# Two filler products ahead of each row-maximum product in the attention stage of a one-core decoder layer

## Chip, cores and metric

One Trainium2 chip, one of its cores. The metric is the device time of one execution in microseconds (us), median over several executions.

## What is computed

A decoder layer over x of 4 x 512 tokens x 512 channels: x plus a causal attention with ternary weights and 8-bit activations (16 heads of 32), then x plus a state-space block driven by a second input (a recurrence over 512 positions for 512 channels and 16 states), then x plus a mixture of 8 experts of which each token uses 2. The part that matters here is the softmax of the attention:

```python
attn = jnp.einsum('bhsd,bhtd->bhst', q, k) / np.sqrt(D).astype(np.float32)
attn = jnp.where(causal[None, None], attn, NEG_INF)
attn = jax.nn.softmax(attn, axis=-1)
out = jnp.einsum('bhst,bhtd->bhsd', attn, v)
```

## The kernel before

Attention and recurrence run interleaved in one loop of 16 turns (4 batch entries x 4 groups), `it` in the code. A turn takes one group of 4 heads of the attention and one group of 128 channels of the recurrence. It has 16 steps `n`, one for each state of the recurrence. The order of the work on each engine is written out by hand: each engine has its own instruction stream with waits on semaphores, and nothing is planned at run time.

The recurrence in step n: ScalarE writes the decay into a PSUM bank (L754), VectorE or GpSimd makes the drive dBu (L1354, L560), VectorE scans (L1371), GpSimd multiplies by C (L567, hC), and three steps later (LAG) TensorE transposes and adds hC into bank 4 (`accumulate`, L1005).

The attention in a turn has two stages. In the first (steps 0 to 6, `MAX_STEP`) TensorE makes the 16 products for the row maxima, `scores(m)`: 4 heads x 4 query tiles, a product of (qt+1) x 128 columns (L1023) and an added 128-column mask (L1025). VectorE takes the maximum over each row (L1390, mx). The products rotate through three PSUM banks (`ps_max`, banks 1 to 3): product m waits until maximum m-3 is taken, product 0 for the stacked q and k, product 1 until ScalarE has copied V out of bank 2 (L764), product 2 until a head's output has left bank 3. At the start of a turn, ahead of product 0, TensorE makes V (L1068) and the step-size product (L1076, in float32). Into the same stage fall the projections of q and k for the next turn: `project_qk` (L984, four products of 512 columns) in step 2 for q and in step 6 for k, behind that step's row-maximum products in TensorE's stream. VectorE takes them out of bank 0 (L1377 for q, L1383 for k). In step 6 VectorE splits the 16 maxima into two bf16 parts (L1394, L1395), in step 7 TensorE transposes them (L1091) and ScalarE copies them (L782, mT).

In the second stage (steps 8 to 15) TensorE makes the transposed products (L1037) with mask (L1039) and shift by the maxima (L1040), ScalarE the exponentials (L796), TensorE the products with V (`values`, L1050); VectorE divides (L1360, L1361).

`identB` is a 128 x 128 bf16 identity, `xqT` the quantised input, transposed, in bf16; both stay in SBUF through the loop.

Of the kernel before, what the change touches and what calls it, by code (L numbers as in the profile page):

```python
# [20 lines left out]
NB, S, E = 4, 512, 512  # L21
# [50 lines left out]
LAG = 3  # L72
DELTA_STEP = [4, 5, 6, 7, 8]
MT_STEP = 7

NDA, NDB, NBB, NCC, NH, NHC, NPT = 2, 4, 4, 4, 4, 4, 3
Q_PARTS, K_PARTS = (0, 0, 1, 1), (0, 1, 0, 1)
# [35 lines left out]
def decoder_layer(nc, x, ctx_t, w_attn_t, in_w_t, ssm_par, xp_t, dt_w_t, router_t, wg_t, wu_t, wd_t,  # L113
                  k_square, k_sel, k_shift, k_head, k_route, out):
    x_tok = x.rearrange("b (t p) c -> b p t c", p=P)
    with ExitStack() as ctx:
# [15 lines left out]
        def take(name, shape, dt, size):  # L132
            nonlocal o
            t = at(name, o, shape, dt)
            o += size
            return t
# [18 lines left out]
        xqT = take("xqT", [P, KT, TOK], BF16, 16 * KB)  # L155
# [36 lines left out]
        identB = take("identB", [P, P], BF16, 256)  # L192
# [92 lines left out]
        ps_k, ps_v, ps_max = bank[1], bank[2], bank[1:4]  # L285
# [346 lines left out]
        def _(act):  # L632
# [111 lines left out]
            with act.Fori(0, TURNS) as it:  # L744
                b, g = it // NG, it % NG
                for n in range(NST):
# [28 lines left out]
                    if n == K_STEP:  # L775
# [3 lines left out]
                        nc.scalar.activation(parts[:, 0], pT[:, 1], ACT.Copy).then_inc(k_hi, 1)  # L779
                    if n == MT_STEP:  # L780
                        act.wait_ge(mT_ps, it + 1)
# [143 lines left out]
        def _(pe):  # L925
            mm = nc.tensor.matmul
# [55 lines left out]
            def project_qk(w, to, nx, done):  # L982
                for k in range(KT):
                    last = mm(to, wT[:, w, k, bass.ds(nx % NG * P, P)], xqT[:, k, bass.ds(nx // NG * S, S)],  # L984
                              start=k == 0, stop=k == KT - 1)
                last.then_inc(done, 1)
# [9 lines left out]
            with pe.Fori(0, TURNS) as it:  # L996
# [12 lines left out]
                def scores(m):  # L1009

                    hh, qt = m // TB, m % TB
                    if m == 0:
                        pe.wait_ge(k_ev, it + 1)
                        pe.wait_ge(d_q, it * 64 + 64)
                        pe.wait_ge(d_k, it * 64 + 64)
                    elif m == 1:
                        pe.wait_ge(v_ev, it + 1)
                    elif m == 2:
                        pe.wait_ge(o_ev, it * HG + 2)
                    else:  # L1020
                        pe.wait_ge(max_done, it * 16 + m - 2)
                    w = (qt + 1) * P
                    mm(ps_max[m % 3][:, 0:w], q_st[:, it % 2, hh, qt * P:(qt + 1) * P], k_st[:, it % 2, hh, 0:w],  # L1023
                       start=True, stop=False, skip_group_check=True)
                    mm(ps_max[m % 3][:, w - P:w], identB[:], maskQ[:], start=False, stop=True,  # L1025
                       skip_group_check=True).then_inc(s_ps, 1)
# [27 lines left out]
                for n in range(NST):  # L1054
# [16 lines left out]
                    if n == DT_STEP:  # L1071
# [5 lines left out]
                           start=True, stop=True).then_inc(dt_ps, 1)  # L1077
                    for m in MAX_STEP[n]:
                        scores(m)
# [4 lines left out]
                    if n == K_STEP:  # L1084
                        pe.wait_ge(q_ev, it + 2)
                        project_qk(1, ps_misc[:], (it + 1) % TURNS, k_ps)
                    if n == MT_STEP:
                        pe.wait_ge(mhl_done, it + 1)
# [70 lines left out]
            with pe.Fori(0, NB - 1) as b:  # L1159
# [11 lines left out]
               start=True, stop=True).then_inc(r_rank, 1)  # L1171
# [503 lines left out]
```

## Time and profile before

| | |
|---|---|
| runs of the kernel | 1541.43, 1556.96, 1555.96 us; median 1555.96 us |
| profiled execution | 1541.15 us, its span 1539.3 us |
| the loop of 16 turns | from 129 to 1037 us of the span |

All times in the rows are microseconds from the start of the span. In the page, busy shares are of the span. The granted clock of TensorE (PEclk) is given as a share of 2.4 GHz: 1.00 is 2.4 GHz and 0.50 is 1.2 GHz, and a value between them is a stretch with both.

### The profile page before, as it was taken

The numbers are of one execution on the slowest core, as the hardware profiler recorded it, in microseconds if no ns is written. First come the engines' busy times: TensorE is split into PE (matmuls) and PEld (weight loads), VectorE is DVE, ScalarE is ACT, GpSimd is POOL, SyncE is SP. The second block draws the span as 40 slices with busy tenths as digits, with TensorE's granted clock in tenths as the row PEclk, the third lists the DMA queues.
The fourth block names the chain that finished last, engine by engine and source line by source line (L and its number), as shares of the span: only waits on it lengthen the run. The fifth ranks groups of instructions, "written<-read, shape, count | busy, mean of one in ns | idle before, by whom it ended". The sixth has DMA issues, their size and how long they took to land.

```text
span 1539.3 us, 25819 instructions
## 1 busy us (share of the span) xinstructions
PE 1087.9 (71%) x6203; PEld 766.7 (50%) x6257; DVE 928.4 (60%) x1589; ACT 637.2 (41%) x1131; POOL 685.1 (45%) x561
## 2 busy tenths in 40 slices
PE   3675867777867876876876876874752059999990
PEld 1232646655645654764664664662542036666650
DVE  5995575575575577467557567567666633443335
ACT  4564444444444444444434434442444722222210
POOL 0005674675675676576576576570001821111110
PEclk9686677767667778667767767786665579999995
DMA  9805998897987998797996997965324332222218
GB/s 345 272 3 115 192 183 162 194 177 163 181 170 164 183 183 181 184 185 161 177 209 138 175 188 150 178 126 205 136 106 135 151 103 82 82 82 86 86 61 334
DMA packets 139781, 245.79 MB, mean 160 GB/s; under 512 B 15552, under 2 KB 40640, under 8 KB 139760
## 3 DMA queue, kind: packets, MB, share of 16 engines
q1 hardware_dynamic: 131776, 222.72, 63.6%
q0 software_dynamic: 5680, 18.65, 3.3%
q10 hardware_dynamic: 2304, 4.20, 0.7%
q8 instruction: 7, 0.11, 0.0%
q14 instruction: 14, 0.11, 0.0%
HBM read 203.49 MB, written 42.02 MB: 159 GB/s over the span
## 4 chain that ended last, share of the span: by engine, by line
PE 42%; DVE 22%; issue 16%; DMA 6%; ACT 6%; POOL 3%; SPq 2%; DVEq 1%; ACTq 1%; POOLq 0%
PE bank L1050 9%; DVE h L1371 7%; PE bank L1213 5%; PE bank L1195 5%; PE bank L1196 5%; PE bank L1005 4%; DVE mx L1390 3%; DMA Cs<-bc_rows 2%; PE bank L984 2%; PE bank L1037 2%; POOL hC L567 2%; DVE dBu L1354 1%; PE bank L1040 1%; DMA o_r<-pair_y 1%; PE bank L1183 1%
## 5 line engine op out<-in xcount | busy, mean ns | idle before, releaser
L567 POOL TENSOR_TENSOR hC<-h,Cs 128x512 f32<-128x512 f32 x256 | 329.0, 1288 | 296.9 <-DVE h L1371 202.4
L1371 DVE TENSOR_TENSOR_SCAN h<-bank,dBu 128x512 f32<-128x512 f32 x256 | 305.4, 1208 | 10.9 <-POOL dBu L560 10.9
L754 ACT ACTIVATE bank<-delta,negA 128x512 f32 x256 | 176.5, 690 | 265.0 <-DVE h L1371 264.7
L1050 PEld LDWEIGHTS bank<-vf,pT 128*128 128x128 f32 x1280 | 227.6, 252 | 42.5 <-ACT pT L796 23.4
L1050 PE MATMUL bank<-vf,pT 128*128 128x33 f32 x1280 | 230.6, 321 | 20.5 <-ACT pT L796 14.2
L1005 PE MATMUL bank<-identF,hC 128*128 128x128 f32 x1024 | 203.4, 337 | 7.0 <-POOL hC L567 7.0
L796 ACT ACTIVATE pT<-bank,cqk 128x512 f32<-128x512 f32 (+3 forms) x256 | 129.7, 523 | 170.8 <-PE bank L1040 100.3
L560 POOL TENSOR_TENSOR dBu<-du,Bs 128x512 f32<-128x512 f32 x128 | 162.6, 1270 | 29.1 <-DMA Bs<-bc_rows 22.4
L1005 PEld LDWEIGHTS bank<-identF,hC 128*128 128x128 f32 x1024 | 159.6, 189 | 22.4 <-issue 10.4
L1023 PE MATMUL bank<-k_st,q_st 128*128 x256 | 91.5, 384 | 101.8 <-DVE mx L1390 66.6
L1390 DVE TENSOR_REDUCE mx<-bank 128x1 f32<-128x128 f32 (+3 forms) x256 | 111.8, 477 | 59.1 <-PE bank L1025 58.9
L1360 DVE RECIPROCAL rden<-bank 128x4 f32<-128x4 f32 x64 | 11.7, 182 | 218.2 <-PE bank L1050 218.2
L1195 PE MATMUL bank<-wg,e_xT 128*128 x468 | 140.8, 314 | 0.0
L1196 PE MATMUL bank<-wu,e_xT 128*128 x468 | 140.8, 314 | 0.0
L620 POOL DMA_INDIRECT pair_y<-e_y,ids x39 | 37.4, 959 | 221.9 <-DVE e_y L1594 221.9
L1037 PE MATMUL bank<-q_st,k_st 128*128 x256 | 101.3, 396 | 19.5 <-ACT mT L782 19.5
L1023 PEld LDWEIGHTS bank<-k_st,q_st 128*128 x256 | 29.0, 113 | 151.4 <-issue 148.4
L1354 DVE TENSOR_TENSOR dBu<-bank,Bs 128x512 f32<-128x512 f32 x128 | 86.9, 679 | 6.8 <-issue 6.2
L1040 PE MATMUL bank<-mT,shift 128*128 128x384 bf16 (+3 forms) x224 | 84.4, 377 | 0.0
L1213 PE MATMUL bank<-wd,e_aT 128*128 (+1 forms) x351 | 82.2, 379 | 1.3 <-DVE e_aT L1588 1.3
L1583 DVE SCALAR_TENSOR_TENSOR e_a<-bank,e_s 128x352 f32<-128x352 f32 x39 | 20.4, 524 | 99.3 <-ACT e_s L901 99.3
L1183 PE MATMUL bank<-identF,e_x 128*128 128x128 f32 x156 | 24.4, 280 | 69.5 <-issue 68.0
(226 smaller groups left out, 1851.6 us busy)
## 6 DMA issues: line engine op xcount, KB each, us to landing
Bs<-bc_rows SPq DMA_DIRECT2D x256, 256.0 KB, 6.9
Cs<-bc_rows SPq DMA_DIRECT2D x256, 256.0 KB, 7.3
slots_x<-zeros SPq DMA_DIRECT2D x1, 10023.0 KB, 37.5
e_x<-slots_x SPq DMA_DIRECT2D x39, 257.0 KB, 3.2
q_st<-q_parts SPq DMA_DIRECT2D x64, 128.0 KB, 6.1
k_st<-k_parts SPq DMA_DIRECT2D x64, 128.0 KB, 6.7
o_r<-pair_y SPq DMA_DIRECT2D x16, 512.0 KB, 9.8
wg<-in_wg_t SPq DMA_DIRECT2D x8, 704.0 KB, 9.1
```

Of the source, the lines that this page charges most:

```text
L560: nc.gpsimd.tensor_tensor(dBu[:, n % NDB], du[:, c], Bs[n % NBB][:], ALU.mult).then_inc(dBu_pool, 1)
L567: nc.gpsimd.tensor_tensor(hC[:, n % NHC], h[:, n % NH], Cs[n % NCC][:], ALU.mult).then_inc(hC_done, 1)
L754: nc.scalar.activation(ps_dA[(n + 2) % NDA][:], delta[:, nx % 2], ACT.Exp, scale=negA[:, nx % NG, (n + 2) % NST:(n + 2) % NST + 1]).then_i ...
L796: nc.scalar.activation(pT[:, i % NPT, 0:w], ps_sc[i % 2][:, 0:w], ACT.Exp, scale=cqk[:, 0:1]).then_inc(exp_done, 1)
L1005: last = mm(ps_y[:, t * P:(t + 1) * P], hC[:, n % NHC, t * P:(t + 1) * P], identF[:], start=n == 0 and t == 0, stop=n == NST - 1, is_trans ...
L1037: mm(ps_sc[i % 2][:, 0:w], k_st[:, it % 2, hh, kt * P:(kt + 1) * P], q_st[:, it % 2, hh, kt * P:S], start=True, stop=False, skip_group_che ...
L1050: last = mm(ps_o[hh % 2][:, qt * (HD + 1):(qt + 1) * (HD + 1)], pT[:, i % NPT, (qt - kt) * P:(qt - kt + 1) * P], vf[:, kt, hh], start=kt = ...
L1195: mm(bank[1 + c][:, 0:FI], xs, wg16[:, e, part, k], start=first, stop=final)
L1196: last = mm(bank[3 + c][:, 0:FI], xs, wu16[:, e, part, k], start=first, stop=final)
L1213: last = mm(bank[6 + c][:], a, wd16[0:w, e, part, f], start=f == 0 and n_term == 0, stop=f == FK - 1 and n_term == 2)
L1371: v.tensor_tensor_scan(h[:, n % NH], ps_dA[n % NDA][:], dBu[:, n % NDB], 0.0, ALU.mult, ALU.add).then_inc(scan_done, 1)
L1390: v.tensor_reduce(mx[:, qt, hh:hh + 1], ps_max[m % 3][:, 0:(qt + 1) * P], AX, ALU.max).then_inc(max_done, 1)
```

## The change

`scores(m)` gets two further products of 512 columns behind its wait and ahead of the product: the identity is the stationary operand, a slice of `xqT` streams through it, and the result goes into the bank that the product overwrites (its first instruction has start=True). There are 16 turns x 16 products x 2 = 512 such instructions. Waits, banks and the other engines' streams stay as they are.

```diff
 MT_STEP = 7
+WARM = 2
...
                     w = (qt + 1) * P
+                    for k in range(WARM):
+                        mm(ps_max[m % 3][:], identB[:], xqT[:, k, 0:S], start=True, stop=True)
                     mm(ps_max[m % 3][:, 0:w], q_st[:, it % 2, hh, qt * P:(qt + 1) * P], k_st[:, it % 2, hh, 0:w],
                        start=True, stop=False, skip_group_check=True)
```

## Rows read from the trace of the kernel before

**Rows 1.** The page: TensorE's busy slices and granted clock, the chain by engine.
```profile
PE   3675867777867876876876876874752059999990
...
PEclk9686677767667778667767767786665579999995
...
PE 42%; DVE 22%; issue 16%; DMA 6%; ACT 6%; POOL 3%; SPq 2%; DVEq 1%; ACTq 1%; POOLq 0%
```

**Rows 2.** Stretches: the loop, then a turn from 641.4 in four parts, another's last.
```profile
core 0: us, PE busy (x) PEld busy (x) DVE busy (x) ACT busy (x) POOL busy (x), PEclk, DMA share, GB/s
129.00:1037.00 908.00, 685.69 (x4044) 518.28 (x4092) 571.67 (x863) 413.57 (x766) 581.95 (x464) 0.72 0.86 174
...
641.40:653.50 12.10, 7.77 (x41) 4.03 (x40) 6.92 (x11) 6.07 (x12) 5.01 (x4) 0.67 0.64 150
653.50:663.60 10.10, 6.64 (x44) 4.50 (x43) 10.10 (x17) 3.81 (x6) 7.00 (x6) 0.89 0.77 169
663.60:670.90 7.30, 1.91 (x12) 1.07 (x10) 7.23 (x11) 2.44 (x4) 6.75 (x6) 0.66 0.98 190
670.90:699.20 28.30, 27.22 (x166) 23.57 (x169) 12.00 (x18) 13.60 (x26) 17.41 (x15) 0.66 0.87 188
...
560.20:585.00 24.80, 23.39 (x167) 20.23 (x169) 12.11 (x18) 13.49 (x26) 17.17 (x15) 0.79 1.04 221
```

**Rows 3.** Timeline of that turn's start: start, us, engine, line, work, idle before and releaser.
```profile
644.28 0.22 PE L1023 MATMUL bank<-k_st,q_st 128*128 x1
...
646.99 0.39 PE L1023 MATMUL bank<-k_st,q_st 128*128 x1 [2.43 <-ACT vf L764]
647.17 0.31 PE L1025 MATMUL bank<-maskQ,identB 128*128 128x128 bf16 x1
...
647.52 0.42 DVE L1390 TENSOR_REDUCE mx<-bank 128x1 f32<-128x256 f32 x1 [2.64 <-PE bank L1025]
...
647.86 1.21 DVE L1371 TENSOR_TENSOR_SCAN h<-bank,dBu 128x512 f32<-128x512 f32 x1
...
650.56 0.31 PE L1025 MATMUL bank<-maskQ,identB 128*128 128x128 bf16 x1
...
650.84 1.21 DVE L1371 TENSOR_TENSOR_SCAN h<-bank,dBu 128x512 f32<-128x512 f32 x1
651.36 1.89 PE L984 MATMUL bank<-xqT,wT 128*128 x4 [0.49 <-ACT sp_ab L712]
...
653.50 0.69 DVE L1377 TENSOR_TENSOR pT<-bank,scale_row 128x512 f32<-128x512 f32 x1 [1.46 <-PE bank L984]
```

**Rows 4.** Timeline of the same turn, its steps 3 to 7.
```profile
656.17 0.27 PE L1023 MATMUL bank<-k_st,q_st 128*128 x1
656.28 0.22 PE L1025 MATMUL bank<-maskQ,identB 128*128 128x128 bf16 x1
...
661.86 0.33 PE L1023 MATMUL bank<-k_st,q_st 128*128 x1 [1.27 <-DVE mx L1390]
...
662.43 1.21 DVE L1371 TENSOR_TENSOR_SCAN h<-bank,dBu 128x512 f32<-128x512 f32 x1
662.58 0.81 PE L984 MATMUL bank<-xqT,wT 128*128 x3
...
663.56 0.66 DVE L1383 TENSOR_TENSOR pT<-bank,scale_row 128x512 f32<-128x512 f32 x1
...
668.13 0.59 PE L1091 MATMUL bank<-identB,mhl 128*8 128x128 bf16 x4 [4.30 <-DVE mhl L1395]
...
670.85 0.60 PE L1037 MATMUL bank<-q_st,k_st 128*128 x1 [1.08 <-ACT mT L782]
```

**Rows 5.** One us of each turn's V product, 16 stretches: a full-clock and a low-clock one.
```profile
642.40:643.40 1.00, 0.70 (x6) 1.00 0.62 53
...
987.00:988.00 1.00, 1.00 (x10) 0.50 0.90 184
```

**Rows 6.** Timeline of a turn that starts at the low clock.
```profile
536.05 0.32 PE L1023 MATMUL bank<-k_st,q_st 128*128 x1
...
536.51 0.74 DVE L1390 TENSOR_REDUCE mx<-bank 128x1 f32<-128x128 f32 x2 [3.59 <-PE bank L1025]
```

**Rows 7.** First 2 us of each turn's second stage, 16 stretches: the first and the last.
```profile
161.50:163.50 2.00, 1.88 (x6) 0.50 1.01 151
...
1014.30:1016.30 2.00, 1.86 (x6) 0.50 0.99 173
```

**Rows 8.** Line L984: minimum, median and maximum duration of one product, ns.
```profile
L984 PE MATMUL bank<-xqT,wT x119: 379/603/635, 123.9 to 1006.7; 128*128 x112, 128*128 128x512 bf16 x7
```

## The prediction

> **What bounds the kernel now.** I read the page's clock line first: over most of the loop TensorE's granted clock is a mixture, and the chain that ended last is mostly TensorE and VectorE [rows 1]. The loop takes 908 us at a mean clock of 0.72 [rows 2], 56.8 us a turn. Then I cut one turn into stretches, because the two stages of the attention have different limits. In the first stage's middle (10.1 us) VectorE is busy all 10.10 us and TensorE 6.64; behind it follow 7.3 us in which VectorE is again full and TensorE does 1.91; in the second stage (28.3 us) TensorE is busy 27.22 [rows 2]. So the first stage ends by VectorE, the second by TensorE. The clock matters most in the second: at a mean clock of 0.66 it took 28.3 us, in another turn at 0.79 it took 24.8 [rows 2]. But the filler stands in the first stage alone.
>
> Last I read, in the first stage, where VectorE does wait for TensorE. There are two places. It waits 2.64 us for product 1, which itself waits 2.43 us for ScalarE's copy of V [rows 3], and it waits 1.46 us for the q projection, which took 1.89 us at the low clock [rows 3]. In the rest VectorE runs from one instruction to the next.
>
> **Price of a filler.** No row shows the filler itself, but the projections are products of the same size and type: 512 columns, bf16. At the low clock four take 1.89 us with a last one of about 0.63, so 0.42 us from start to start; at the full clock three take 0.81 with a last one of 0.38, so 0.215 [rows 3, 4, 8]. A pair costs 0.84 or 0.43 us of the stream. Bounds: two single durations at their longest, 2 x 0.635 = 1.27 us [rows 8], and nothing where TensorE would have been idle. I take the pace from start to start, since the pair and the product follow each other directly.
>
> **Product 0.** In a turn like that of [rows 3] its filler costs nothing: product 0 is done by 644.5, and product 1 waits for the V copy until 646.99 anyway. Without that cover it would be 0.43 us. It does something else: it adds 1024 columns just before the clock falls. In 11 of 16 turns the V product ran at the full clock, in 5 at the low one [rows 5]. In this turn the clock was high at product 0 (0.22 us for 128 columns) and low at product 1 (0.39 us for 256, against 0.27 at the full clock) [rows 3, 4]. I take it that the filler holds it high in those 11 turns, or brings it back before the q projection.
>
> **Product 1.** Its filler stands behind the wait for V, so it can't use the 2.43 us of idle: it starts when the product would have started. Cost at the full clock 0.43 us, less what the product and mask gain, 0.49 to the mask's end at the low clock against 0.33 at the full one [rows 3, 4]: +0.27 us on VectorE's path, since the maximum, the scan and all that follows queue behind it. At the low clock +0.84.
>
> **Products 2 to 4** are wanted by VectorE only after a maximum (0.42) and a scan (1.21) [rows 3]. At the full clock three pairs with their products pass in time: nothing on the path. **Products 5 and 6** stand ahead of the q projection, which waits 0.49 us for ScalarE behind them [rows 3]; two full-clock pairs are partly idle time in front of product 5, partly these 0.49 us. I cost them at nothing. At the low clock the projection would be about 1.0 us late: the last mask streams until some 650.67, plus 2 x 0.84 is 652.35, against 651.36.
>
> **The q projection** at the full clock takes 0.81 + 0.215 = 1.03 us for its four products instead of 1.89: -0.86 us, all on the path, as VectorE waits 1.46 for it. The next limit is VectorE itself, whose scan ends at 652.05 [rows 3], 0.34 us before the new end of the projection. If the clock stays low: 0.
>
> **Products 7 to 13** meet a VectorE that is never idle; TensorE has 3.5 us free in these 10.1 [rows 2] and the products run ahead by a bank. I cost them at nothing; the cover is that idle time, which seven full-clock pairs (3.0 us) nearly fill. **Products 14 and 15** are different: product 14 waits 1.27 us for a maximum, 15 follows at once, and behind both stands the k projection, done at 662.58 + 0.81 = 663.39, while VectorE takes it at 663.56, directly after its scan [rows 4]. Two pairs push it 0.86 us, less a slack of 0.1 to 0.2: +0.7 us. Queued behind VectorE's wait are three maxima, the split, the transposes L1091, ScalarE's copy and the first product of the second stage. Bounds: 0 (the split later waits for less) and 1.7 (low clock).
>
> *A rule against the change.* Product 14's idle of 1.27 us ends with a maximum [rows 4], and the filler comes after that. The Trainium skill (TensorE: Matmul & The Clock Gate, "Step-by-step: what each phase is for") says that products stay in program order and only weight loads are pulled ahead. By it no filler steps aside for the product, and the 0.27 and 0.7 stand as above. Were fillers overtaken, the sum would be 16 x -0.86 = -14 us. No row of before shows a case in which they could be.
>
> **The clock into the second stage.** This would be the large gain, and I don't count it. After the k projection TensorE has only an accumulation and then 4.30 us of idle until the transposes, another 1.08 before the second stage [rows 4], and no filler stands there. All 16 second stages start at 0.50, the first and the last as shown [rows 7]. In step 6 TensorE works at the full clock until just before this gap [rows 4] and loses it all the same; filler further ahead changes nothing in the gap.
>
> **Sum.** Turns with a full-clock start: +0.27 - 0.86 + 0.7 = +0.1 us. Turns with a low-clock start: there product 0 is what VectorE waits for, 3.59 us [rows 6], and products 0 and 1 both pay a low-clock pair: 2 x 0.84 - 0.86 + 0.7 = +1.5. Together 11 x 0.1 + 5 x 1.5 = +9 us. On the profiled execution's 1541.15 that is 1550. The four executions of before lie at 1541 (twice) and 1556 (twice), mean 1549; the profiled one is at the lower end, the median of the runs at the upper. How long a second stage sits at the low clock moves it by 3.5 us from turn to turn [rows 2], and each shift of the turns deals this anew; so I put +9 on the mean of the four: 1558 us.
>
> **Rivals.**
>
> *The clock doesn't rise in time (slower).* If the filler leaves the clock low from product 1 to the q projection, four pairs cost 3.4 us, of which VectorE's maximum and scan cover 1.63: +1.7; products 5 and 6 delay the projection by 1.0, nothing is gained there, and k costs 0.7. That is +3.4 us a turn, 16 x 3.4 = +55: 1596 on the profiled execution, 1604 on the mean. It decides where the clock is still 0.50 at the q projection. For it: in [rows 3] TensorE has product after product from 646.99 on and still runs the q projection at 651.36 low. Against it: these stretches have waits in them, and with filler TensorE streams without a pause there.
>
> *The clock lives through the gap (faster).* If the second stages started high, each would take at most the 24.8 us of the better turn instead of 28.3 [rows 2]: 16 x -3.5 = -56, so 1485 on the profiled execution. Against it is that all 16 start low after a full-clock step 6.
>
> *Half the low-clock time comes back (faster).* The first stage is at the low clock for 12.1 x 0.33 x 2 + 10.1 x 0.11 x 2 = 10.2 us of a turn [rows 2]; if TensorE set its pace, half of that, 5.1 us, would be gained, 16 x -5.1 = -82 us: 1459. Against it, VectorE is the full engine there. The Trainium skill states this rule (same page, "Terms": the penalty is the throttled time times one minus the clock's share). The trace bears it out only where VectorE waits for TensorE, 1.46 us.
>
> *The delays are absorbed (faster).* If k's 0.7 and product 1's 0.27 vanish in waits for GpSimd or ScalarE, only -0.86 stays: -14, 1527 on the profiled execution, 1535 on the mean.
>
> **Chances.** Forecast 0.55, clock not in time 0.22, absorbed 0.12, through the gap 0.08, half the low time 0.03. About 1%, 15 us, can be told from no change: against the median of 1556, faster is below 1540, slower above 1571. The forecast with its spread of some 10 us gives 0.08 to slower and 0.02 to faster; the absorbed case is split between same and faster. That makes faster 0.17, same 0.53, slower 0.30. The forecast's own range is 1545 to 1572; the range for 8 in 10 goes from the absorbed case to just under the slow one, 1533 to 1600.
>
> **What would show it.** Right: q projection at some 1.03 us, and VectorE's wait before L1377 down from 1.46 us to some 0.6; a new wait of about 0.7 us before L1383; clock 1.00 in the first stage's middle and 0.50 at the start of every second stage. Wrong: q projections still at 1.89 (slow rival), second stages that start at 1.00 (fast rival), or VectorE waiting for many of the products 7 to 13, which would make TensorE the bound of the first stage.

## The result and the profile after

| | before | after |
|---|---|---|
| median of 20 runs each, us | 1555.93 | 1554.53 |
| lowest to highest, us | 1532.34 to 1564.82 | 1543.97 to 1566.90 |
| profiled execution: time, span, us | 1541.15, 1539.3 | 1558.64, 1556.8 |
| ratio to before, 95% interval | | 1.0057 (1.0031 to 1.0083) |

The ratio says +0.57% (0.31 to 0.83), some 9 us, while the medians stand the other way round by 1.4 us. The ratio leaves out, as slow, the runs that are more than 1.5% above the fastest of their kernel: 11 of the 20 of before, whose fastest is 1532.34, and none of the changed kernel's. The means of all 20 runs each are 1553.37 and 1555.29: +1.9 us, give or take some 4.5. So a cost of 9 us is not shown by the times, which spread over 32 us before and 23 after; they say that the change moves the whole by less than 1%. What it does is read from the stretches.

First the page and the stretches of the changed kernel, which answer to [rows 1, 2]. The stretches are of a turn that starts at the full clock: V product to q evacuation, to k evacuation, to the first product of the second stage, to the next turn.

```profile
PEclk9687778689778879779689779878665569999995
```

```profile
core 0: us, PE busy (x) PEld busy (x) DVE busy (x) ACT busy (x) POOL busy (x), PEclk, DMA share, GB/s
129.00:1037.00 908.00, 728.93 (x4436) 531.73 (x4499) 565.66 (x852) 406.24 (x750) 574.68 (x460) 0.81 0.92 173
655.70:667.10 11.40, 8.52 (x56) 4.79 (x55) 6.95 (x12) 5.25 (x11) 4.30 (x4) 1.00 1.01 146
667.10:677.80 10.70, 9.18 (x60) 5.29 (x59) 10.14 (x17) 5.01 (x9) 8.35 (x8) 1.00 0.98 154
677.80:684.50 6.70, 2.07 (x13) 1.22 (x12) 6.63 (x10) 2.15 (x4) 6.16 (x5) 0.68 1.03 178
684.50:713.20 28.70, 27.61 (x167) 23.95 (x170) 12.01 (x18) 13.61 (x26) 17.49 (x15) 0.66 1.03 190
```

The clock did rise: 0.81 over the same stretch of the loop where it was 0.72, and 1.00 up to the k evacuation where it was 0.67 and 0.89 [rows 2]. The second stage starts and runs as before, at a mean of 0.66, and takes 28.7 us against 28.3. TensorE's busy time in the 10 us of steps 3 to 6 rose from 6.64 to 9.18, VectorE's stayed at 10.1, and the stretch became 10.7 long.

The timeline of that turn shows the two places where VectorE waits for TensorE, and the new third one (to be laid beside [rows 3, 4]).

```profile
661.14 0.61 PE L1025 MATMUL bank<-xqT,identB 128*128 128x512 bf16 x2 [1.94 <-ACT vf L765]
661.58 0.27 PE L1026 MATMUL bank<-k_st,q_st 128*128 x1
...
661.95 0.42 DVE L1393 TENSOR_REDUCE mx<-bank 128x1 f32<-128x256 f32 x1 [2.42 <-PE bank L1028]
...
665.79 1.03 PE L985 MATMUL bank<-xqT,wT 128*128 x4 [0.35 <-ACT sp_ab L713]
...
667.08 0.69 DVE L1380 TENSOR_TENSOR pT<-bank,scale_row 128x512 f32<-128x512 f32 x1 [0.60 <-PE bank L985]
...
675.35 0.61 PE L1025 MATMUL bank<-xqT,identB 128*128 128x512 bf16 x2 [0.42 <-DVE mx L1393]
...
676.01 0.59 PE L1025 MATMUL bank<-xqT,identB 128*128 128x512 bf16 x2
...
676.72 1.03 PE L985 MATMUL bank<-xqT,wT 128*128 x4
...
677.78 0.69 DVE L1386 TENSOR_TENSOR pT<-bank,scale_row 128x512 f32<-128x512 f32 x1 [0.56 <-PE bank L985]
681.72 0.59 PE L1094 MATMUL bank<-identB,mhl 128*8 128x128 bf16 x4 [3.54 <-DVE mhl L1398]
```

A pair of fillers takes 0.44 us from its start to the product's (661.14 to 661.58). The q projection takes 1.03 us instead of 1.89, and VectorE's wait for it falls from 1.46 to 0.60. The k projection is pushed by the pairs of products 14 and 15, and VectorE, which did not wait for it, now waits 0.56. TensorE still idles 3.54 us ahead of the transposes of the maxima.

To compare all kernels I took from each timeline, for the 15 turns after the first, the start of the V product, of the q and k evacuations and of the second stage's first product; the first stage ends and the second begins there, and the second ends with the next V product (14 of them). "Full" and "low" are turns whose V product runs for the most part at the full or the low clock; a V product with both makes the 5 low turns of [rows 5] into 4 here.

| us, means of turns | V to q, full (turns) | V to q, low (turns) | q to k | first stage | second stage (range) |
|---|---|---|---|---|---|
| before | 11.96 (11) | 10.99 (4) | 10.13 | 28.65 | 28.12 (24.8 to 31.9) |
| after | 11.46 (11) | 11.98 (4) | 10.70 | 28.96 | 28.41 (24.8 to 31.9) |
| e1 | 11.76 (12) | 11.97 (3) | 10.81 | 29.41 | 26.52 (24.8 to 28.7) |
| e2 | 12.07 (15) | | 10.70 | 29.44 | 28.54 (28.4 to 28.7) |
| e3 | 11.08 (9) | 10.94 (6) | 10.06 | 27.91 | 27.65 (24.8 to 29.3) |
| e4 | 11.43 (7) | 10.66 (8) | 10.19 | 28.00 | 27.24 (24.6 to 31.6) |
| e5 | 10.54 (4) | 10.72 (11) | 10.06 | 27.65 | 28.34 (26.2 to 31.0) |
| e6 | 11.16 (11) | 11.13 (4) | 10.27 | 28.55 | 28.41 (24.8 to 33.0) |
| e7 | 13.16 (15) | | 12.42 | 31.87 | 27.02 (24.8 to 31.9) |
| e8 | 10.97 (1) | 10.96 (14) | 10.25 | 28.33 | 27.54 (23.4 to 31.2) |
| e9 | 10.22 (6) | 11.09 (9) | 10.06 | 28.01 | 26.79 (21.4 to 30.4) |
| e10 | 11.47 (15) | | 10.06 | 28.43 | 21.31 (21.2 to 21.4) |
| e11 | 11.83 (9) | 11.06 (6) | 10.61 | 29.05 | 25.85 (22.7 to 30.1) |
| e12 | 11.97 (15) | | 10.42 | 29.17 | 26.41 (24.8 to 28.6) |

In turns that start at the full clock the filler wins 0.50 us to the q evacuation and loses 0.57 to the k evacuation. In those that start low it loses 0.99 and 0.57. Behind the k evacuation a part comes back: from there to the second stage's first product it is 6.83 us before and 6.66 after, on the mean, so that 0.31 us a turn reach the second stage (28.65 to 28.96).

### The profile page after: what moved, and what is told of

The parts are those of the page before. It is cut to its first block, busy times and chain, and to the rows that moved or that the text cites. A ratio compares the mean times of both kernels' runs of the same rounds, so it can differ in the third digit from the quotient of the medians.

```text
span 1556.8 us, 26827 instructions
## 1 busy us (share of the span) xinstructions
PE 1146.0 (74%) x6699; PEld 794.7 (51%) x6769; DVE 929.0 (60%) x1589; ACT 638.0 (41%) x1131; POOL 683.4 (44%) x561
## 4 chain that ended last, share of the span: by engine, by line
PE 42%; DVE 23%; issue 16%; DMA 8%; ACT 5%; SPq 3%; DVEq 1%; POOL 1%; ACTq 1%; POOLq 0%
PE bank L1053 9%; DVE h L1374 6%; PE bank L1216 5%; DVE mx L1393 5%; PE bank L1198 5%; PE bank L1199 5%; PE bank L1006 4%; DMA Cs<-bc_rows 4%; PE bank L1025 2%; PE bank L1040 2%; DMA k_parts<-parts 2%; DVE dBu L1357 2%; PE bank L1043 1%; DMA o_r<-pair_y 1%; PE bank L1186 1%
## 5 line engine op out<-in xcount | busy, mean ns | idle before, releaser
L1006 PE MATMUL bank<-identF,hC 128*128 128x128 f32 x1024 | 188.9, 319 | 12.1 <-POOL hC L568 12.1
L1025 PE MATMUL bank<-xqT,identB 128*128 128x512 bf16 x480 | 153.5, 398 | 57.6 <-DVE mx L1393 26.0
L561 POOL TENSOR_TENSOR dBu<-du,Bs 128x512 f32<-128x512 f32 x128 | 162.6, 1271 | 35.9 <-DMA Bs<-bc_rows 29.3
L1006 PEld LDWEIGHTS bank<-identF,hC 128*128 128x128 f32 x1024 | 148.1, 178 | 22.2 <-POOL hC L568 12.8
L1025 PEld LDWEIGHTS bank<-xqT,identB 128*128 128x128 bf16 x512 | 40.3, 101 | 95.9 <-DVE mx L1393 46.1
L1026 PE MATMUL bank<-k_st,q_st 128*128 x256 | 78.4, 306 | 0.0
```

The source lines that it names most:

```text
L561: nc.gpsimd.tensor_tensor(dBu[:, n % NDB], du[:, c], Bs[n % NBB][:], ALU.mult).then_inc(dBu_pool, 1)
L1006: last = mm(ps_y[:, t * P:(t + 1) * P], hC[:, n % NHC, t * P:(t + 1) * P], identF[:], start=n == 0 and t == 0, stop=n == NST - 1, is_trans ...
L1025: mm(ps_max[m % 3][:], identB[:], xqT[:, k, 0:S], start=True, stop=True)
```

## The experiments

Ratios are to the kernel before, with their 95% intervals.

**e1, filler ahead of products 0 to 6 alone.**

```diff
-                    for k in range(WARM):
+                    for k in range(WARM if m <= 6 else 0):
```

> Filler ahead of products 0 to 6 alone. My theory (the gain is the q projection at the full clock, the late cost is the filler of products 14 and 15 ahead of the k projection): from the q to the k evacuation 10.06 us again instead of 10.70, from the V product to the q evacuation as in the changed kernel, about 11.4 us in turns that start at the full clock and 12.0 in the others; 16 x -0.64 = -10 us against the changed kernel, ratio to before 0.997 to 1.000. Rival (TensorE is the bound of steps 3 to 6 as a whole, so any low-clock or filler time there counts): 10.06 too, but the ratio would stay at 1.005 because the second stages get longer by what the first ones gain.

Measured 1.0002 (0.9963 to 1.0040). From V to q it is 11.76 and 11.97, where 11.4 and 12.0 were expected, and q to k did not fall to 10.06: it is 10.81. In 4 of the 15 turns it is 10.06, in 8 about 11.24. A turn of the second kind, first TensorE's stretches on both sides of 541.2, then its k projection:

```profile
535.60:541.20 5.60, 2.88 (x24) 1.00 0.81 167
541.20:546.90 5.70, 4.51 (x18) 0.54 0.79 197
```

```profile
544.89 1.91 PE L985 MATMUL bank<-xqT,wT 128*128 x4
```

With the early filler the clock rises early, and with no filler behind it, it falls again while TensorE is busy half of the time (2.88 of 5.60 us); the k projection then takes 1.91 us. I had not forecast this: the filler of products 7 to 13 is not without use. In every turn of the changed kernel, of e2 and of e3, which have it, the k projection ran at the full clock.

**e2, filler ahead of products 7 to 15 alone.**

```diff
-                    for k in range(WARM):
+                    for k in range(WARM if m >= 7 else 0):
```

> Filler ahead of products 7 to 15 alone. My theory: from the V product to the q evacuation 12.06 us (full-clock start) and 11.2 (low-clock start) as in the kernel before, q projection 1.89 us again, from the q to the k evacuation 10.70 as in the changed kernel: 16 x 0.64 = +10 us, ratio to before 1.005 to 1.008. Rival (the late cost needs the early filler, because it comes from the stream being full): q to k 10.06 and a ratio of 1.000.

Measured 1.0102 (0.9997 to 1.0207), wide because it rests on the three lowest of its six runs, 1543 to 1566; the others reach 1591. The stretches decide: 12.07 to the q evacuation as in full-clock turns before, 10.70 to the k evacuation as in the changed kernel, in every turn. The late cost is the late filler's own.

**e3, filler ahead of all products but 1, 14 and 15.**

```diff
-                    for k in range(WARM):
+                    for k in range(WARM if m not in (1, 14, 15) else 0):
```

> Filler ahead of all products but 1, 14 and 15. My theory: the q projection stays at 1.03 us, product 1 loses its 0.27 to 0.43 us and the k projection its 0.64; V product to q evacuation about 11.0 us in full-clock turns and 11.2 in low-clock ones, q to k 10.06; 11 x -1.0 + 5 x 0 = -11 us on before, ratio 0.991 to 0.996. Rival (without product 1's filler the clock falls ahead of the q projection): 1.89 us again and 12.0 us to the q evacuation, ratio 1.000.

Measured 0.9980 (0.9940 to 1.0020). The stretches are as my theory had them, 11.08, 10.94 and 10.06, and the first stage is 27.91 us against 28.96. The time fell by less than the 11 us expected, 3 us, and the interval includes none. Where the rest went isn't shown: the profiled execution is the fastest of the twelve (1523.0 us against a median of 1535.84), and its second stages are no longer than those of before.

**e4, the gap filled.** The kernel before, with

```diff
                     if n == MT_STEP:
-                        pe.wait_ge(mhl_done, it + 1)
                         pe.wait_ge(k_ev, it + 2)
+                        for k in range(GAP):
+                            mm(ps_misc[:], identB[:], xqT[:, k % KT, 0:S], start=True, stop=True)
+                        pe.wait_ge(mhl_done, it + 1)
...
+                    if n == MT_STEP + 1:
+                        for k in range(GAP_2):
+                            mm(ps_sc[0][:], identB[:], xqT[:, k % KT, 0:S], start=True, stop=True)
```

> The kernel before, without filler ahead of the products, but with 16 fillers of 512 columns between the k evacuation and the transposes of the maxima (into bank 0) and 6 ahead of the first product of the second stage (into bank 1). My theory (the second stage starts at the low clock because TensorE has nothing to do for some 4.3 us and then 1.1 us ahead of it): second stages start at 1.00 and take 24.8 us or less instead of 28.2 on the mean, 16 x -3.4 = -54 us or more, ratio 0.965 or lower. Rival (the clock falls by what the second stage itself does, its small float32 products, however it starts): first products at 1.00, then low again within some us, second stages at 27 us or more, ratio 0.985 to 1.00.

Measured 0.9833 (0.9765 to 0.9901), 1513.57 us. All 16 second stages now start at 1.00, where all 16 started at 0.50 before [rows 7] and in the changed kernel. The first and the last of the changed kernel, then those of e4:

```profile
core 0: us, PE busy (x), PEclk, DMA share, GB/s
164.60:166.60 2.00, 1.83 (x6) 0.50 1.06 116
...
1026.90:1028.90 2.00, 1.88 (x6) 0.50 0.71 170
```

```profile
core 0: us, PE busy (x), PEclk, DMA share, GB/s
158.90:160.90 2.00, 1.03 (x7) 1.00 0.89 175
989.20:991.20 2.00, 1.01 (x7) 1.00 1.07 174
```

So the gap is what loses the clock. But neither theory gave the size: one stage kept the clock nearly to its end and took 24.6 us, and 7 of the 14 lost it 2.7 to 4.6 us in and took 24.6 to 31.6. One of each in e4, the second with the parts on both sides of the fall:

```profile
core 0: us, PE busy (x) PEld busy (x) DVE busy (x) ACT busy (x) POOL busy (x), PEclk, DMA share, GB/s
551.60:576.20 24.60, 19.64 (x168) 16.81 (x168) 12.50 (x20) 13.54 (x26) 17.03 (x15) 0.99 0.95 219
323.80:355.40 31.60, 30.13 (x169) 26.30 (x170) 12.12 (x18) 13.61 (x26) 17.59 (x15) 0.62 0.86 197
323.80:326.40 2.60, 1.37 (x9) 0.80 (x10) 2.47 (x3) 1.68 (x4) 2.60 (x4) 1.00 1.00 224
326.40:350.00 23.60, 23.60 (x117) 20.96 (x117) 7.87 (x11) 8.88 (x18) 12.50 (x10) 0.50 1.02 228
```

In the fast one TensorE is busy only 19.64 of 24.60 us: at the full clock its own work no longer fills the stage.

**e5, e8, fillers at the start of the second stage as well.** Both have e4's edit and five fillers more ahead of the first product with V; e5 has e3's filler besides, e8 none ahead of the row-maximum products.

```diff
                         scores_t(i)
+                        if i == 1:
+                            for k in range(GAP_3):
+                                mm(ps_o[0][:], identB[:], xqT[:, k % KT, 0:S], start=True, stop=True)
```

> Filler ahead of all products but 1, 14 and 15, the gap filled as in e4 (16 and 6), and 5 more fillers ahead of the second stage's first product with V, where TensorE waits 1.2 us for an exponential and the clock fell in e4. My theory (the clock is lost wherever TensorE has such a wait, and the first stage has gains of its own): second stages at the full clock from start to end, 24.6 to 25.5 us as in e4's turns that kept it, q projection at 1.03 us, q to k 10.06; 16 x (-3.2 - 0.6) = -60 us on before, ratio 0.955 to 0.97. Rival (the second stage's own products lose the clock later on): stages of 24.6 and of 28 mixed as in e4, ratio 0.975 to 0.985.

> The kernel before with the gap filled as in e4 and the 5 fillers ahead of the first product with V, none ahead of the row-maximum products. My theory (e4's second stages of 28 to 32 us come from the clock's fall in that wait): all second stages 24.6 to 26 us, ratio 0.965 to 0.975. Rival (the clock falls later in the stage all the same): half of them at 27 or more, ratio 0.98 as in e4.

e5 measured 0.9850 (0.9798 to 0.9903), e8 0.9858 (0.9791 to 0.9926). Neither of my theories held; both ratios lie near those of the rivals, and in e8 11 of the 14 stages take 27 us or more. e5 had the q projection at the full clock, q to k 10.06, a mean clock of 0.89 over the loop, and yet second stages of 28.34 us on the mean, no shorter than before. The early fall of e4 is gone: in each of e5's 14 stages the clock holds for 16.6 to 21.7 us. Then it falls, so that the stages' mean clock is 0.81 to 0.94. The loop and one stage of 31 us in e5, that stage on both sides of the fall, then the waits of the whole kernel on the rows of B and C (total, times, longest):

```profile
core 0: us, PE busy (x) PEld busy (x) DVE busy (x) ACT busy (x) POOL busy (x), PEclk, DMA share, GB/s
129.00:1037.00 908.00, 755.92 (x4912) 533.24 (x4978) 578.95 (x877) 417.60 (x772) 582.36 (x464) 0.89 0.94 176
...
272.70:303.70 31.00, 24.12 (x172) 20.98 (x174) 14.40 (x22) 13.52 (x26) 18.33 (x15) 0.82 1.03 187
272.70:292.50 19.80, 15.62 (x130) 12.86 (x131) 11.44 (x16) 9.60 (x19) 12.37 (x10) 1.00 1.03 190
292.70:302.70 10.00, 7.62 (x38) 7.36 (x38) 1.81 (x5) 3.72 (x8) 4.96 (x4) 0.50 1.03 180
```

```profile
DVE dBu L1366 <- DMA Bs<-bc_rows: 92.0, 38, 5.0
...
POOL hC L569 <- DMA Cs<-bc_rows: 62.9, 33, 4.3
POOL dBu L562 <- DMA Bs<-bc_rows: 41.9, 38, 1.7
```

In the kernel before, these waits were 22.4 us for GpSimd's B and 19.8 for C, with next to nothing on VectorE; in the changed kernel they had already grown to 29.3 and 47.9. In the stage shown, VectorE waited 4.69 us for B and TensorE 3.72 us for an exponential, and the clock fell in this stretch:

```profile
290.43 0.69 DVE L1366 TENSOR_TENSOR dBu<-bank,Bs 128x512 f32<-128x512 f32 x1 [4.69 <-DMA Bs<-bc_rows]
...
293.87 1.91 PE L1054 MATMUL bank<-vf,pT 128*128 128x33 f32 x8 [3.72 <-ACT pT L798]
```

So the next limit is a transfer. The chain through that stage names two candidates: the transfers themselves, and SyncE's queue. The staged k took 9.27 us from its issue to its landing; SyncE issued four more loads meanwhile and then stood some 4.6 us in the wait for it (280.81 to 285.44), with the next loads of B and C behind that wait. e9's expectation takes the whole 9.3 us for SyncE's wait, which is too much.

```profile
276.02 9.27 DMA k_parts<-parts
...
290.37 8.30 DMA Cs<-bc_rows
```

```profile
279.91 0.90 SPq L403 DMA_DIRECT2D Cs<-bc_rows  x1
285.44 2.74 SPq L426 DMA_DIRECT2D k_st<-k_parts  x4
288.47 0.52 SPq L400 DMA_DIRECT2D Bs<-bc_rows  x1
```

**e9, e11: the queue.** e5 and e4 with the waiting loads moved to later steps.

```diff
-PARTS_IN = {7: 0, 11: 1}
+PARTS_IN = {8: 0, 13: 1}
```

> e5 with the loads of the stacked q and k for the next turn one and two steps later (steps 8 and 13 instead of 7 and 11). In e5 the chain showed SyncE waiting 9.3 us for the staged k to land, with the loads of B and C queued behind that wait. Theory Q (SyncE's blocked queue makes the full-clock second stages wait for B and C): second stages of 24 to 26 us, ratio to before 0.96 to 0.97. Theory D (the transfers themselves are the bound, the DMA share is 0.94 over the loop): no gain over e5, ratio 0.98 to 0.99.

> e4 (gap filled with 16 and 6) with the later loads of the stacked q and k of e9. Theory Q: below e4, ratio 0.965 to 0.975. Theory D: as e4, 0.98 to 0.99.

e9 measured 0.9786 (0.9732 to 0.9841), 1510.91 us; e11 0.9801 (0.9745 to 0.9857). e9 lies between its two theories, e11 where the transfers themselves were to be the bound. Each point is under that of its kernel without the move, with intervals that overlap; second stages went from 28.34 to 26.79 us, one down to 21.4, and from 27.24 to 25.85. That the queue is a part of it is likely and not shown by the times; the whole it is not. Both kernels beat the one before and the changed one.

**e10, e12: the traffic.** B and C to 64 partitions inside the loop, in e5 and in the kernel before. `load_C` is changed likewise. The first loads stay whole, and two more, of C, go ahead of the loop. What these kernels leave out is the copy of each row for the other 64 partitions, which compute with rows of an earlier state.

```diff
-            def load_B(n, b):
-                sp.dma_start(Bs[n % NBB][:], bc_rows[n:n + 1, bass.ds(b * S, S)].broadcast_to([P, S])).then_inc(d_B[n % NBB], 16)
+            def load_B(n, b, w=P // 2):
+                sp.dma_start(Bs[n % NBB][0:w], bc_rows[n:n + 1, bass.ds(b * S, S)].broadcast_to([w, S])).then_inc(d_B[n % NBB], 16)
```

> e5 with the B and C rows spread to 64 of 128 partitions in the loop (the other half computes with rows of an earlier state), which leaves out half of the loop's main traffic. Theory D (transfers are the bound at the full clock): DMA share falls to some 0.55, waits for B and C nearly vanish, second stages of 21 to 23 us, ratio to before 0.94 to 0.955. Theory Q (the blocked queue): the waits for B and C stay, ratio 0.975 or more. Third possibility (the full clock gives the second stage nothing more): second stages at 24.6 us, ratio 0.96.

> The kernel before with B and C spread to 64 of 128 partitions in the loop, as in e10, and no filler at all (the other half computes with rows of an earlier state). A control: if the second stage of the kernel before is set by TensorE at its low clock and not by transfers, first stages stay at 28.6 us and second stages at 26 to 28 us on the mean, ratio 0.985 to 1.00. If transfers set it there too, second stages fall to 24 us or less, ratio 0.96 or lower.

e10 measured 0.9263 (0.9205 to 0.9321), e12 0.9884 (0.9818 to 0.9951). With half of the traffic the same fillers as in e5 give second stages of 21.2 to 21.4 us in every turn after the first, at a clock of 1.00 throughout. Without filler the same halving is worth 1.2%, and second stages stay at 24.8 to 28.6. The loop and two second stages of e10:

```profile
core 0: us, PE busy (x) PEld busy (x) DVE busy (x) ACT busy (x) POOL busy (x), PEclk, DMA share, GB/s
129.00:1037.00 908.00, 758.49 (x5260) 519.25 (x5260) 649.88 (x1028) 449.01 (x823) 587.78 (x470) 0.94 0.40 121
...
317.00:338.40 21.40, 20.21 (x173) 17.21 (x174) 12.08 (x18) 13.40 (x26) 17.41 (x15) 1.00 0.46 135
...
863.70:885.10 21.40, 20.23 (x174) 17.23 (x175) 12.06 (x18) 13.39 (x26) 17.38 (x15) 1.00 0.47 135
```

TensorE is the bound again there (20.2 of 21.4 us). So the transfers are what kept the full clock from paying in e5: 28.34 us with them, 21.31 with half of them. They also account for the clock's late fall in e5: the same products with the same fillers never lose it in those 14 stages of e10, so the stage's own work does not lose it by itself. Halving the loads also shortens what SyncE's queue waits for, so how much is bytes and how much the queue stays open.

**e6, e7: one and four fillers** (`WARM = 1`, `WARM = 4`), one execution each; the kernel before had a median of 1550.35 us beside them.

> One filler instead of two ahead of each product. My theory (each of the two late fillers costs its 0.215 us): q to k evacuation 10.06 + 0.2 to 0.3 us; the clock still up before the q projection, so V product to q evacuation 11.2 us in full-clock turns. Rival (the late cost is the presence of a filler, a switch of weights and not its columns): 10.6 to 10.7 us as with two.

> Four fillers ahead of each product. My theory (products 7 to 13 are covered only as long as their filler fits into TensorE's 3.5 us of idle in steps 3 to 6): seven times 0.86 = 6.0 us don't fit, so from the q to the k evacuation more than 10.06 + 1.5, some 12.5 to 14 us, with VectorE waiting for row-maximum products; product 1 +0.86, in all +3 to +5 us a turn, 1600 to 1640 us. Rival (the filler overlaps VectorE at any length, the late pair alone counts): 10.06 + 1.5 = 11.6 us, about 1580 us.

e6: 1551.25 us, q to k 10.27, so about 0.2 us for one filler per product against 0.64 for two: the cost goes with the columns beyond a slack of some 0.2, and is not that of the weights' switch. With one filler the clock was still low in a part of some q projections (three turns with 12.0 us to the q evacuation, where VectorE waited 1.07 to 1.10 us for it instead of 0.60), while others were at the full clock; that the mean in full-clock turns met the expected 11.2 is luck. e7: 1579.48 us, q to k 12.42, between the two figures expected; the time fits the rival's. What VectorE waited for there is the k projection alone:

```profile
  PE bank L985: 36.4, 16
```

36.4 / 16 = 2.28 us a turn ahead of L1386 are nearly all of the 2.36 that 12.42 has over 10.06. My picture of VectorE waiting for products 7 to 13 was wrong: with four fillers each they still come in time, and the whole lateness shows at the k projection, the last in TensorE's queue. It is more than the 1.5 us that the rival counts for products 14 and 15, so fillers further ahead are a part of it.

## Why the prediction was right

**The sum.** Forecast was +9 us, +0.1 in turns with a full-clock start and +1.5 in the others. Up to the k evacuation the turns give -0.50 + 0.57 = +0.1 and +0.99 + 0.57 = +1.6, so the terms are right. That the ratio gives 9 us as well is luck: of what the two evacuations lose, 0.31 us a turn reach the second stage, about 5 us in 15 turns, and over all runs the means differ by 1.9. The forecast of 1558 us stands beside a median of 1554.53 over runs from 1544 to 1567. Each shift of turns deals anew which second stages are long: their mean went from 28.12 to 28.41 with the same range, and the profiled executions differ by 17.5 us.

**The price of a filler.** From the projections' pace I took 0.43 us for a pair; 0.44 in the timeline. No filler stepped aside: product 1 starts 0.44 us after its filler does, in program order. The rule of the Trainium skill (TensorE: Matmul & The Clock Gate, "Step-by-step: what each phase is for"), that products stay in program order, agrees with this trace.

**Product 1 and product 0.** In the full-clock turn shown, product 0's filler ran where TensorE waits anyway, and the clock was still up at the V copy's end: product 1's 256 columns took 0.27 us, not 0.39. No run takes product 0's filler away alone. Product 1 cost nearly the 0.43 of its pair: in e3, without its filler, full-clock turns are 0.38 us shorter to the q evacuation than in the changed kernel (11.08 against 11.46); the +0.27 of the sum is this less what the product and its mask gain by the clock.

**The q projection.** -0.86 us forecast, 1.89 to 1.03 measured, and 1.03 in all 16 turns; VectorE's remaining wait was forecast at 0.6 and is 0.60.

**The k projection.** +0.7 forecast, 0.64 measured from the usual 10.06 to 10.70 (0.57 on the means), a new wait of 0.56 where some 0.7 was expected. e2 shows that it is there without the early filler, e3 that it goes with fillers 14 and 15.

**Products 7 to 13.** At no cost, as forecast; but e1 shows a use that I had not seen, and e7 that VectorE doesn't wait for their maxima even with four fillers each, more than my 3.5 us of idle would cover.

**The clock into the second stage.** Not counted, rightly: the first and the last second stage of the changed kernel, like the 14 between, start at 0.50. The reason given (no work in the gap) was shown by e4.

**The rivals.** The clock rose in time, so the slow one is out; delays absorbed: both are there up to the k evacuation, and 0.17 us a turn of them is absorbed behind it. The price of the fast rival, 24.8 us for every second stage that starts high, was wrong in kind: e5 starts them all high and they take 28.34, e10 shows 21.31. I had priced the full clock by a turn at a mean clock of 0.79, which e12 has at 24.8 too with half of the traffic, and no term for the transfers stood beside that price. The clock's mean rose from 0.72 to 0.81 over the 908 us of the loop and the time did not fall, because it rose where VectorE is the bound. By the rule of the Trainium skill (same page, "Terms") that rise would give back an estimated 908 x 0.09 = 82 us; this case does not bear it out.

## What to carry to other kernels

A filler that raises the clock is worth what the other engines wait for TensorE in the stage where it stands; read that wait, not the clock's mean. Put it where TensorE waits anyway and where nothing urgent is queued behind it: here, by the stretches, product 1 and the last two products are the wrong places, and the gap ahead of the TensorE-bound stage is the right one (e4, ratio 0.983). Before pricing a faster engine by its best stretch, ask what comes next: here transfers at a DMA share of 0.94 took back most of it, and only with half of them did every second stage reach 21.2 to 21.4 us.

## What the runs showed of the hardware that was not expected

With TensorE busy about half of the time at the full clock (2.88 of 5.60 us in e1), the clock fell to 0.50 in steps 3 to 6, though in 13 of 15 turns of the kernel before, the same products ran through those steps, k projection included, at the full clock once it had risen late (q to k 10.06).

The second stage's length jumps between turns of the same work, 24.8 to 31.9 us, by how long it stays at 0.50. With halved transfers that is nearly all: in e12 stages at a mean clock of 0.78 to 0.80 take 24.8 to 25.1 us and those at 0.66 or 0.67 take 28.3 to 28.6. With whole transfers, stages at 0.79 to 0.81 take 24.8 to 27.6 us in the kernel before. Where the clock never fell and the transfers were halved, 14 second stages lie within 0.20 us of each other (21.20 to 21.40).
